# Second experts' first-half blocks placed beside the context attention, in an eight-layer kernel

### What is the reference?

```python
x = x + tanh(g_xattn[0]) * L0_xattn(ctx, layernorm(x))    # 16 heads, context
x = x + tanh(g_ffn[0])   * L0_ffn(layernorm(x))           # ternary, 128-512-512-512-128
x = x + tanh(g_xattn[1]) * L1_xattn(layernorm(x), ctx)    # 16 heads, context and self
x = x + tanh(g_ffn[1])   * L1_ffn(layernorm(x))           # causal attention, then 8 experts, top 2
x = x + tanh(g_xattn[2]) * L2_xattn(ctx, layernorm(x))    # 8 heads, context, masked
x = x + tanh(g_ffn[2])   * L2_ffn(layernorm(x))           # 8 experts, top 2, gelu, 128-512-128
x = x + tanh(g_xattn[3]) * L3_xattn(layernorm(x), ctx)    # linear, plus depooled context rows
x = x + tanh(g_ffn[3])   * L3_ffn(layernorm(x))           # silu gate, quantized, 128-512-128

# L2_ffn
probs = softmax(xf @ Wg.T + bg); tp, ti = top_k(probs, 2); w = one_hot(ti) weighted by tp
h = gelu(einsum('td,efd->tef', xf, W1) + b1); y = einsum('tef,edf->ted', h, W2) + b2
out = einsum('ted,te->td', y, w)
```

### Which lines change?

Half 0's blocks of the second experts are handed to the side work of the context attention as soon as half 0 is sorted, instead of after the attention; half 1's table is made when half 1 is sorted, ahead of half 1's blocks. For that the blocks get buffers of their own, half 1 takes over half 0's ring states, and the attention's rings shrink (rows of 4 pairs in place of 6, 6 exp slots in place of 8). The sort's fronts go from rank 2 to rank 1. The context chains of the last attention start behind the table of half 1. The bias of the second experts is loaded earlier. The three-way split of the keys in the first attention goes from VectorE to GpSimd. The plan reckons 1.2 times for TensorE, 1300 ns for a change of ScalarE's function, 7000 ns for a fetched row set, and lets an engine run ahead by 5000 ns in place of 3000.

```diff
@@ -92,7 +92,7 @@
         self[name] = value
-LANDING = {"xs": 2800, "x": 20000, "cst": 8000, "v": 6800, "cx": 5000, "moe": 9000, "k8": 5000, "q8": 5000, "ks": 5000, "scatter": 3500, "gy": 3500, "zero": 60000}
+LANDING = {"xs": 2800, "x": 20000, "cst": 8000, "v": 6800, "cx": 5000, "moe": 9000, "k8": 5000, "q8": 5000, "ks": 5000, "scatter": 3500, "gy": 7000, "zero": 60000}
 def reckon(s):
@@ -224,6 +225,11 @@
         self.steps.append(s)
         chain = reckon(s)
         t, times = 0, {}
+        wanted = "gelu" if kind == "block_up" and s.i else {"weights": "exp", "gate_exp": "exp"}.get(kind, "silu" if kind == "q_up" and s.silu else None)
+        if wanted and wanted != self.functions:
+            self.functions = wanted
+            chain = [(e, ns + 1300 if e == "act" else ns) for e, ns in chain]
+        chain = [(e, 1.2 * ns if e == "pe" else ns) for e, ns in chain]
         need = [c for v in fields.values() for c in self.counts(v) if c not in self.fresh]
         uses = [u for v in fields.values() for u in self.uses(v)]
         if chain[0][0] != "pe":
@@ -424,24 +430,24 @@
...
         self.buf = [[self.block_buffers(self.CF, 2048, self.CF[:, 5120:6144], 512), self.block_buffers(self.KF, 0, self.KF[:, 3072:4096], 512)],
-                    [self.block_buffers(self.CF, 0, HBF[:, 0:2048], 1024)] * 2]
+                    [Step(wc=cut(self.CF, 4096, 512, 2), xs=cut(self.CF, 5120, 256, 3), xT=cut(self.QF, 4096, 256, 2), ys=cut(self.QF, 4608, 256, 3),
+                          h=cut(self.WB, 4096, 1024, 2), work=work) for work in (self.WB[:, 4096:5120], HBF[:, 0:1024])]]
...
@@ -528,7 +534,7 @@
     def can(x):
         e = starts.get(x.unit, "pe")
         t = P.ready(x.need() if callable(x.need) else x.need)
-        if e != "pe" and P.clock.get(e, 0) > P.clock["pe"] + 3000:
+        if e != "pe" and P.clock.get(e, 0) > P.clock["pe"] + 5000:
             return False
         return t <= max(P.clock["pe"], P.clock.get(e, 0)) + 100
@@ -731,7 +737,7 @@
         return t
     def k_split(p):
-        sp_free[p % 2], k_raw[p] = split_in(("sp32", p % 2), k_raw[p], 1)
+        sp_free[p % 2], k_raw[p] = split_in(("sp32", p % 2), k_raw[p])
     def k_store(p):
         k_in[p] = store(k_raw[p], (("k", 0, 128, "sc_k"),), p)
@@ -1201,7 +1207,7 @@
     def experts_of(i, **fields):
-        return Step(i=i, placed=0, scatters=[0, 0], scattered=[None] * 2, sorted=[None] * 2, xf_free=[None] * 2, t_free=[None] * 2, stored=[None] * 2, loaded=[None] * 2, done=[None] * 2, **fields)
+        return Step(i=i, placed=0, scatters=[0, 0], scattered=[None] * 2, sorted=[None] * 2, xf_free=[None] * 2, t_free=[None] * 2, stored=[None] * 2, loaded=[None] * 2, done=[None] * 2, tables=[Step(), Step()], last=[({},) * 5] * 2, **fields)
     E1 = experts_of(0, gi=5, chunks=2, xf=(("HB", 6), ("HB", 7)), t=(0, 1), weight="router_w", scale="g2", bcol=None, plus=None)
     E2 = experts_of(1, gi=6, chunks=4, xf=(("AT", 0), ("sp32", 0)), t=(2, 3), weight="WgT", scale="gamma", bcol="beta", plus=1e-8)
@@ -1270,11 +1276,12 @@
         return [*([n0] if E.i else []), n1, n2, n3, n4, n5, n6, n8, (base, ()), *[(lambda j=j: n9(j), lambda: got["p"]) for j in range(4)]]
-    def blocks(E, h, t_w, start, bank):
-        loaded, turned, w_ready, up_full, stored = {}, {}, {}, {}, {}
-        h_done, t_full, down_full = {}, {}, {}
-        c = Step()
+    def blocks(E, h, t_w, start, bank, only_table=False):
+        turned, w_ready, h_done = {}, {}, {}
+        loaded, up_full, stored, t_full, down_full = ({j - NBLK: x for j, x in was.items() if j >= NBLK - 3} for was in E.last[h])
+        c = E.tables[h]
         def table():
             if E.sorted[h] is None:
@@ -1283,6 +1290,9 @@
             do("block_table", i=E.i, h=h, need=(E.sorted[h], start), done=c.tab)
             do("y_index", i=E.i, h=h, done=c.idx)
             return None
+        if only_table:
+            return [(table, lambda: E.sorted[h])]
         def load(j):
             if j < NBLK:
@@ -1325,8 +1335,10 @@
                 E.stored[h] = (c.idx, *(stored[NBLK - 1 - i] for i in range(3)))
                 E.loaded[h] = tuple(loaded[NBLK - 1 - i] for i in range(3))
                 E.done[h] = (*E.stored[h], down_full[NBLK - 1])
-        return [(table, lambda: E.sorted[h]), loads, *[u for n in range(NBLK + 2) for u in (
+                if E.i and not h:
+                    E.last[1] = loaded, up_full, stored, t_full, down_full
+        return [*([] if c else [(table, lambda: E.sorted[h])]), loads, *[u for n in range(NBLK + 2) for u in (
             (lambda n=n: first(n), lambda n=n: loaded.get(n, ())),
             (lambda n=n: second(n), lambda n=n: (turned.get(n - 1, ()), w_ready.get(n - 1, ()), h_done.get(n - 2, ()))))]]
@@ -1388,13 +1400,30 @@
     def finish2(b, k, t):
         finish_add(2)(b, k, t)
         if b % 4 == 3:
-            add(fronts[b // 4 % 2], sorted_front(E2, b // 4))
-    A2.side, A2.every = 3, 1
+            add(fronts[b // 4 % 2], sorted_front(E2, b // 4), 1)
+    A2.side, A2.every, A2.R, A2.slots = 3, 1, 4, 6
     may2 = lambda p, what: what != "n1" or 2 * p + 1 < added1[0]
     begin2, run2, *_ = attention(A2, prep_ctx(A2, "sc_q3", False, lambda p: given2(p)), finish2, may2, {8: 10, 9: 11})
-    E2.begin, E2.end = after_f1, lambda h: third() if h else None
+    L3 = {}
+    def table2():
+        if "a2" not in after:
+            return False
+        chain([*blocks(E2, 1, t_2["w"], after["a2"], misc, True), contexts], 1)
+        return None
+    def blocks2():
+        if "a2" not in after or "idx" not in E2.tables[1]:
+            return False
+        chain([*blocks(E2, 1, t_2["w"], after["a2"], misc), lambda: half(1)])
+        return None
+    def end2(h):
+        chain([table2] if h else [*blocks(E2, 0, t_2["w"], (after_f1, E1.done), misc), lambda: half(0), blocks2], 1 if h else 3)
+    E2.begin, E2.end = after_f1, end2
     got1, added1 = {}, [0]
     def fetch1(b):
@@ -1423,11 +1452,10 @@
     do("moe2_small_load")
     t_2["bg"] = dma("dma_bg")
     do("k8_ones", need=E1.done[0])
-    k8_ones = inc("act", "clear_act"), inc("pool", "clear_pool")
-    q8_free[:] = [after_f1] * 6
-    k8_free[:] = [after_f1] * 2 + [k8_ones[0]] * 2 + [k8_ones[1]] * 2
+    k8_ones = inc("act", "clear_act")
+    q8_free[:] = [after_f1] * 4
+    k8_free[:] = [after_f1] * 2 + [k8_ones] * 2
     vr_free[:] = [after_f1] * 3
-    pt_free[6:8] = E1.xf_free
     begin2()
     chain([(lambda b=b: fetch1(b), lambda b=b: E1.stored[b // 16] or ()) for b in range(B)], 2)
     chain([(lambda b=b: add1(b), lambda b=b: got1.get(b, ())) for b in range(B)], 1)
@@ -1437,13 +1465,13 @@
             drain(lambda: E1.stored[1] is not None)
             do("moe2_load", need=E1.done[1])
             t_2["w"] = dma("dma_moe2", 2)
+            do("b2_load", need=E1.xf_free)
+            t_2["b2"] = dma("dma_b2")
     run2(more)
-    after_a2 = now()
-    do("b2_load", need=after_a2)
-    t_2["b2"] = dma("dma_b2")
+    after_a2 = after["a2"] = now()
     def layer3(w):
@@ -1625,21 +1653,26 @@
                 units.append((step(what, j), lambda what=what, j=j: got["q2" if what is turn else "T", j]))
             return units
-        return setup, context, own, lane
-    L3 = {}
-    def third():
-        L3["units"] = setup, context, *_ = layer3((now(), E2.xf_free))
         def contexts():
+            if "ws" not in tok:
+                return False
             for c in range(2):
+                free["up", c] = w, E2.t_free
+                free[f"sil{c}0"] = w, E2.xf_free
                 chain([f for g in range(c, NG, 2) for f in context(g)], 1)
-        chain([*setup, contexts], 1)
+            for j in range(4):
+                free["h", 1, j] = w, E2.tables[1].idx
+            return None
+        return setup, contexts, own, lane
+    def contexts():
+        return L3["units"][1]() if "units" in L3 else False
     ring[1] = misc_turn[1] = 8
+    L3["units"] = layer3(after_a2)
+    chain(L3["units"][0])
     got2, added2 = {}, set()
     def fetch2(b):
@@ -1670,7 +1703,6 @@
             add(lanes[g % len(lanes)], [*[(lambda b=b: add2(b), lambda b=b: got2.get(b, ())) for b in range(4 * g, 4 * g + 4)], *own(g)], 1)
         return None
-    chain([*blocks(E2, 0, t_2["w"], after_a2, bank), lambda: half(0), *blocks(E2, 1, t_2["w"], after_a2, bank), lambda: half(1)])
     drain(lambda: not side)
     do("out_wait")
     return P
...
```

More of the change, by code:

```diff
@@ L199, in __init__ @@
         self.bank_free = {}
+        self.functions = None
         self.first = "pe"
@@ L426, in __init__ @@
         VAF, VSF, HBF = flat32(self.VA), flat32(self.VS), flat32(self.HB)
+        cut = lambda F, o, w, k: [F[:, o + w * i:o + w * i + w] for i in range(k)]
         self.t_buf = [self.xn[:, :, 256:512], self.xT[:, :, 256:512], *(VSF[:, 512 * i:512 * i + 512].rearrange("p (a b) -> p a b", a=2) for i in range(2))]
```

(22 more changed lines are left out.)

### Where does the old version spend its time?

The page is one execution under the profiler, slowest core; times in us unless marked ns, Lnnn a source line. Parts: engine busy times, 40 slices in busy tenths (PEclk is TensorE's granted clock), DMA queues, the critical chain, the costliest instruction groups (busy, mean ns, idle before and its releaser), DMA issues. The chain is left out here.

```text
span 2265.2 us, 42227 instructions
## 1 busy us (share of the span) xinstructions
PE 1704.1 (75%) x14902; PEld 1201.5 (53%) x14902; DVE 1250.1 (55%) x3759; ACT 1057.1 (47%) x2175; POOL 687.5 (30%) x1139
## 2 busy tenths in 40 slices
PE   1758879999868888889898886576586388387635
PEld 1434546766646666645455565455344277376522
DVE  4566655443356667647656544245476422457767
ACT  2434543433245556535444454343344376186546
POOL 4232200200242222123543212433455541621550
PEclk9977869999979988879878899788667599699856
DMA  6535639210045564432211212245554122222200
GB/s 181 119 77 121 128 92 279 43 33 1 0 90 94 98 114 87 78 93 52 53 50 44 60 41 66 57 109 122 161 121 97 41 69 79 77 66 66 57 24 19
DMA packets 189755, 184.44 MB, mean 81 GB/s; under 512 B 29508, under 2 KB 177924, under 8 KB 183556
## 3 DMA queue, kind: packets, MB, share of 16 engines
q1 hardware_dynamic: 180540, 145.04, 27.9%
q10 hardware_dynamic: 816, 19.92, 3.0%
q0 software_dynamic: 8192, 16.79, 2.6%
HBM read 119.47 MB, written 80.74 MB: 88 GB/s over the span
## 5 line engine op out<-in xcount | busy, mean ns | idle before, releaser
L2121 DVE TENSOR_REDUCE mneg<-psb 128x4 f32<-128x512 f32 (+1 forms) x576 | 385.9, 684 | 244.7 <-PE psb L1732 215.7
L2500 ACT ACTIVATE HB<-psb 128x512 f32<-128x512 f32 x384 | 222.1, 596 | 208.4 <-PE psb L1732 195.8
L1732 PE MATMUL psb<-K,Q 96*128 96x128 bf16 x1280 | 186.2, 247 | 71.6 <-DVE mneg L2121 37.9
L2733 POOL TENSOR_SCALAR rs<-mv 128x2 f32<-128x2 f32 (+1 forms) x96 | 22.1, 230 | 690.1 <-DVE mv L2081 681.8
L2500 ACT ACTIVATE HB<-psb,bias 128x512 f32<-128x512 f32 x192 | 131.5, 685 | 201.8 <-PE psb L1732 159.1
L1732 PE MATMUL psb<-Q,K 99*128 99x128 bf16 x1280 | 146.4, 246 | 92.2 <-DMA Q<-mT 90.1
L1732 PEld LDWEIGHTS psb<-K,Q 96*128 96x128 bf16 x1280 | 110.1, 110 | 129.9 <-issue 52.3
L1732 PEld LDWEIGHTS psb<-Q,K 99*128 99x128 bf16 x1280 | 108.0, 112 | 127.3 <-issue 111.6
L1732 PE MATMUL psb<-K 128*128 128x256 f32 x576 | 157.2, 421 | 21.8 <-DVE K L2301 7.3
L1732 PE MATMUL psb<-HB,VA 128*9 128x128 f32 (+1 forms) x2560 | 151.1, 313 | 13.6 <-ACT OE L2505 9.4
L1732 PE MATMUL psb<-KS,Q 96*128 96x128 bf16 x1024 | 149.2, 237 | 4.6 <-DVE mneg L2121 4.6
(11 more groups left out here) (459 smaller groups left out, 3933.2 us busy)
## 6 DMA issues: line engine op xcount, KB each, us to landing
tok_rows<-in_zero ACTq DMA_DIRECT2D x16, 1152.0 KB, 32.5
K<-sc_k SPq DMA_DIRECT2D x32, 384.0 KB, 5.2
Q<-sc_q SPq DMA_DIRECT2D x32, 384.0 KB
sc_q<-comp SPq DMA_DIRECT2D x48, 192.0 KB, 2.2
K<-tok_rows SPq DMA_DIRECT2D x72, 128.0 KB
y_rows<-K SPq DMA_DIRECT2D x72, 128.0 KB
sc_q<-comp SPq DMA_DIRECT2D x48, 128.0 KB, 2.1
vraw<-in_ctx SPq DMA_DIRECT2D x48, 128.0 KB, 7.0
```

The costliest lines, as they stand in the source:

```text
L1732: return pe.e.matmul(out, w, x, start=start, stop=stop, skip_group_check=True)
L2121: t = e.tensor_reduce(m.mneg[:, s.b % 4, s.i * A.per:(s.i + 1) * A.per], PSB[s.use.bank].rearrange("p (h k) -> p h k", h=A.per), AX.X, ALU ...
L2500: a.done(act(m.HB[:, s.slot, :], PSB[s.use.bank], ACT.Exp, bias=bz), s.use.drained)
L2733: then(e.tensor_scalar(r0, var, EPS, None, ALU.add))
```

### How long did it take before?

| what | value |
|---|---|
| time, median of 3 (lowest, highest) | 2266.86 us (2264.17, 2267.66) |
| profiled execution: time, span | 2267.65 us, 2265.2 us |
| mean granted TensorE clock | 0.842 |
| busy, share of the span: TensorE (PE) | 1704.1 us, 75% |
| VectorE (DVE) | 1250.1 us, 55% |
| ScalarE (ACT) | 1057.1 us, 47% |
| GpSimd (POOL) | 687.5 us, 30% |

### Did it help?

The kernel now needs 2.2% more time.

| | before | after |
|---|---|---|
| median of 10 runs | 2268.19 us (2259.58 to 2277.64) | 2318.86 us (2306.31 to 2329.29) |
| ratio, 95% interval | 1 | 1.0221 (1.0193 to 1.0249) |
| span of the profiled execution | 2265.2 us | 2309.9 us |
| mean granted TensorE clock | 0.842 | 0.831 |

The account below looks back on a forecast made before the run. Bound by order more than any engine: 50 us from earlier blocks plus 40 from the second hole, less half of up to 19 us of table loads and about 10 for half-0 lanes, about 70 us; 2195 us, range 2150 to 2255.

Parts of the forecast that it names:

- The new weights of the plan: Changed plan constants, reordering everything before the second experts' blocks; with the GpSimd splits taken as nothing, plus or minus 10 us.
- The first-half blocks were to start near 1715 us: Second experts' first-half blocks start near 1715 instead of 1805 us; of those 90 us, 40 taken back by attention, 50 left.
- The two holes: TensorE's waits before the second experts' first-half and second-half blocks; 50 us and some 40 us, together 90 us on the path.
- The first hole: 1775 to 1800 us, TensorE has 3.4 us of work in 25; second experts wait for the sort, then the table.
- The second gave 18 us of the 40 forecast: Waits at the second half's start, 13.4 us at 1928 and 9.6 us at 1965; an early table saves some 40 us.
- The last 140 us stay: At the kernel's end, final groups of the gated layer; their 140 us were to remain unchanged.
- The splits on GpSimd: Splits moved to GpSimd; with the plan's new weights taken as nothing, plus or minus 10 us.
- The feared alternation of exp and gelu: ScalarE switches exp and gelu: ten to fifteen more loads, up to 19 us; at worst every block, 48 loads, 62 us.
- a rival: Exp and gelu alternate every block, narrower rings stall attention, new order costs early stages; near 2285 us; slower given 0.13.

### Why was the prediction wrong?

The change was forecast to save some 70 us and cost 50 us. The main cause of its being slower is the factor 1.2 by which the plan reckons TensorE's steps. With that line alone taken out of the change the kernel ran at 0.9969 (0.9942 to 0.9996) of the time before, against 1.0221 (1.0193 to 1.0249) with it: 1.0221 / 0.9969 = 1.025, about 57 us. All four new plan constants, put alone into the kernel before, made it 1.0172 as long; the factor alone was not put into it. But 0.9969 is a gain of some 7 us where 70 were forecast. So a second step failed by about as much: no first-half block of the second experts got as far as its gelu beside the context attention, since the sort of its rows ended late and the plan loaded the first of them 22 us after that.

- **The new weights of the plan were taken as "nothing, plus or minus 10 us".** They cost 57 us by the factor. The plan's clock only sets the order in which steps are put into the engines' queues, but it does so for the whole kernel. The second attention (context and self), whose code the diff leaves alone, went from 324 to 357 us with the factor and took 326 us without it. In VectorE's order most copies of V there (11 of 16) stand three maxima of scores earlier with the factor than before or without it. VectorE waited up to 4.2 us at such a copy for its rows. In 300 us of that stage TensorE waited 40.6 us for the maxima, where it had waited 9.6 us for them and 28.0 us for a DMA of row maxima. At one such copy VectorE stood for 3.23 us, with three maxima behind it, and TensorE for 3.44 us. The Trainium skill, page "PSUM — Partial Sum Buffer", section "Engine vs sequencer instructions", says that ScalarE's, VectorE's and GpSimd's queues are strictly first in, first out; the trace agrees, with three maxima standing 3.23 us behind that copy. Of the 32 us that the factor costs this attention, TensorE is idle for 18 us, and the same 4282 matmuls are recorded as busy 14 us longer, at a mean granted clock of 0.87 against 0.89. That the order moves, and that TensorE then waits some 40 us for the maxima, both with the factor and not without it, is measured. Why the order moves is read from the code: with TensorE's steps reckoned longer, a load's fixed landing time (6.8 us for V in the plan) seems to pass within fewer of them. By the stages of the two profiled executions, with the factor against without: 8 us lost until the first attention's end, 31 in the second, 15 gained until the causal attention ends, 22 lost behind it, 3 in the context attention, 5 until the last block of half 0 (the first 16 batches), 29 gained until that of half 1, 18 lost in the tail, together 43 of the 44 us between the spans, 2309.9 and 2265.7 us.
- **The first-half blocks were to start near 1715 us, once 16 batches are sorted.** The 16th batch left the context attention at 1726 us, and its front of the sort, a chain over four engines, ended 73 us later, at 1800 us; before the change it had ended 100 us behind its batch, at 1790 us, after the attention's end at 1764 us. So the step that failed is the time from a batch's end to the end of its sort: the forecast's 1715 us left some 25 us for it, as the 16th batch had ended at 1690 us before. The table stood at 1811 us, the first rows of a block were loaded at 1822 us, and the first gelu of a block ran at 1841 us, behind the attention's end at 1836 us and 30 us later than before. Of the attention's idle TensorE time only the last 25 us were open to blocks, and the plan's order did not use them; I had put 50 us on it. Without the factor the sort ended at 1747 us, 39 us before the attention's end, and even there the first gelu, at 1792 us, came behind that end.
- **The context attention's own length** was not a term of the sum. It went from 196 to 247 us. Without the factor it was still 244 us, with the fronts of the sort at their old rank 219 us. In the kernel before, narrow rings alone made it 204 us and the new plan constants alone 220 us. With all four old constants in the change it was 236 us, and 218 us when the wide rings came back and the blocks went behind it. Each part adds some, and they do not add up singly.
- **The two holes were to give 90 us.** From the attention's end to the last block of half 0 it took 131 in place of 158 us, and from there to the last block of half 1 170 in place of 188 us. That is 45 us, and the attention's extra 51 us outweigh it. The first hole went because the attention ended 72 us later and the sort only some 10 us later, not because blocks filled it. The second gave 18 us of the 40 forecast, and without the factor nothing (199 us).
- **"The last 140 us stay."** The tail grew from 154 to 173 us. Three adds on VectorE waited 27.8 us in it for fetched rows, where two had waited 11.0 us before. That these waits make the tail longer is not shown: with the new constants alone in the kernel before they came to 33.0 us, in a tail of 149 us.
- **The splits on GpSimd** were taken as nothing and were a gain in the old order: with the old plan constants the first attention ended at 308 us in place of 325. Of the whole change only that edit acts on this stage then, and three runs without the factor gave 306 to 309 us; no run had the edit by itself. With the factor no gain shows: 317 us with the edit, and 313 us with the new constants but not the edit.
- **The feared alternation of exp and gelu** did not come, as blocks and attention did not overlap. ScalarE loaded its tables 5 times in the stretch of the first blocks, 2 of them for the gate's exp, and 7 times in that stretch before, at 1.28 us each.

The forecast named a rival, an alternation of exp and gelu, narrow rings and a costly new order, ending near 2285 us. It had the right side. Its first reason was wrong, its other two right in kind: the narrow rings alone cost 1.35% of the kernel before, though through a later sort and hardly through a starved attention.

What stays open: which of the other three constants makes the change faster than with all four old (0.9969 against 1.0115), what the early blocks cost or bring without the narrow rings, and what of the context attention's longer time is due to each of rings, early fronts and early table. The likely form of it, that steps of the sort stand in front of ready steps in the queues, was not tested by itself.

### What carries over to other kernels?

When a diff changes the cost model of a static scheduler, treat every stage as changed: compare the length of each stage in the two traces, first of all of those whose code is the same, and look for an engine that waits for a transfer with ready work behind it. Before moving work into an earlier stage, read from the trace when its input is ready there, not when the stage has idle time; here the input came 37 us before the stage's end, and its table only 25 us before. Test constants of a scheduler one at a time, since one of four cost 2.5% while the other three together gained 1.5% in the new order.

### What was not expected of the hardware?

A three-way split of 128x256 values takes GpSimd 0.67 us for each of its two subtractions, against 0.43 us on VectorE, and the casts 0.40 us against 0.35 to 0.54 us; yet with the old plan constants the first attention was shorter with the splits there (308 against 325 us). From 60 to 310 us of the kernel before VectorE was busy 158 of 250 us, with the scores' maxima in its queue, and GpSimd 60.

The mean granted clock of TensorE fell from 0.70 to 0.58 over the context attention as it grew from 196 to 247 us: with more waits between its matmuls the engine was at the lower of its two levels, 1.2 GHz, for more of the time. As many matmuls (1256 and 1257) were recorded as busy for 136.1 us before and 149.5 us after. In the second attention 4282 matmuls took 288.0 us at 0.89 without the factor and 301.9 us at 0.87 with it. So a stage with more waits seems to pay for them a second time; that was not tested by itself.
